# A graph attention stage that walks its blocks backwards and takes the destination rows from a stored run, spread by a scan

## The diff under test

`second_gate` multiplies the scale of its last step by `is_tail`, so that rows which are no tail are zero, and SP stores the whole block in order to the new table `x2_run`, beside the scatter. `attention_sums` takes the blocks from last to first. SP loads `x2_run` and the row `same_next` (1 where the next edge has the same destination), ACT copies the loaded rows to the `ends` tile, PE transposes them with the source rows as before, and on DVE a reversed scan over 64x512 gives every edge the row of its run's tail, with the first column of one block carried to the next. The four gathers of destination rows go away. The four gathers of source rows are issued as two before the state's four and two behind them. `ends_t` has two buffers; ACT copies only the source half.

```diff
+    x2_run = dram("x2_run", [BLOCKS * P, G * D])
...
+            def store(n, i, s):
+                sp.wait_ge(finished, n + 1)
+                hold(sp, ph.passed)
+                sp.dma_start(st["x2_run"][bass.ds(n * P, P)], flat(out[s][:])).then_inc(stored[s], 16)
...
+                    store(n - 1, i + s - 1, 1 - s)
...
+            store(BLOCKS - 1, BLOCKS // 2 - 1, 1)
+            for s in (0, 1):
+                sp.wait_ge(stored[s], 16 * (BLOCKS // 2))
...
+                    dve.wait_ge(stored[s], 16 * i)
                 steps.then(nc.vector.reciprocal(rstd[:], root[:]))
+                hold(dve, ph.passed)
+                steps.then(nc.vector.tensor_tensor(rstd[:], rstd[:], st["is_tail"][:, bass.ds(n * G, G)], ALU.mult))
                 nc.vector.tensor_tensor(out[s][:], v[s][:], bcast(rstd[:], D), ALU.mult).then_inc(finished, 1)
...
-        ends_t = ph.sb("ends_t", [P, G * P])
+        near = [ph.sb(f"near{s}", [P, G, D]) for s in (0, 1)]
+        ends_t = [ph.sb(f"ends_t{s}", [P, G * P]) for s in (0, 1)]
+        same = [ph.sb(f"same{s}", [P, G * P]) for s in (0, 1)]
...
+        def back(n):
+
+            return BLOCKS - 1 - n
+
+        @block.sync
...
+            def load_near(n, i, s):
+                if not fresh(n):
+                    sp.wait_ge(near_put, n - 1)
+                    hold(sp, ph.passed)
+                sp.dma_start(flat(near[s][:]), st["x2_run"][bass.ds(back(n) * P, P)]).then_inc(near_in[s], 16)
+
+            def load_same(n, i, s):
+                if not fresh(n):
+                    sp.wait_ge(spread, n - 1)
+                    hold(sp, ph.passed)
+                sp.dma_start(same[s][0:D, :], st["same_next"][bass.ds(back(n), 1)].broadcast_to([D, BLOCK])
+                             ).then_inc(same_in[s], 16)
+
+            def step(n, i, s, first, last):
+                if there(n + 2, BLOCKS):
+                    load_near(*ahead(n, i, s, 2))
+                    load_same(*ahead(n, i, s, 2))
+
+            for s in (0, 1):
+                load_near(s, 0, s)
+                load_same(s, 0, s)
+            over_pairs(sp, BLOCKS, step)
+
         @block.gpsimd
         def _(pool):
-            def dst_rows(s):
-                gather_rows(nc, [(ends[s][:, q, 0:D], q) for q in range(G)], st["attn_x"], dst_i[s],
-                            gathered[s], ph.passed)
-
-            def src_rows(s):
-                gather_rows(nc, [(ends[s][:, q, D:P], q) for q in range(G)], st["attn_x"], src_i[s],
-                            gathered[s], ph.passed)
+            def src_rows(s, tiles):
+                gather_rows(nc, [(ends[s][:, q, D:P], q) for q in tiles], st["attn_x"], src_i[s], gathered[s], ph.passed)
             def step(n, i, s, first, last):
                 more = there(n + 2, BLOCKS)
                 if more:
                     pool.wait_ge(indexed, n + 3)
                     pool.wait_ge(ends_turned, n + 1)
-                    dst_rows(s)
+                    src_rows(s, (0, 1))
                 pool.wait_ge(staged, n + 1)
                 if not fresh(n, 1):
                     pool.wait_ge(scattered[1 - s], 64 * last_use(i, s))
                 gather_rows(nc, [(state[s][:, q, :], q) for q in range(G)], st["attn_tab"], row_i[s], state_in[s],
                             ph.passed)
                 if more:
-                    src_rows(s)
+                    src_rows(s, (2, 3))
                 pool.wait_ge(updated, n + 1)
                 hold(pool, ph.passed)
                 for q in range(G):
@@ -2501,8 +2541,7 @@
             for s in (0, 1):
                 pool.wait_ge(indexed, s + 1)
-                dst_rows(s)
-                src_rows(s)
+                src_rows(s, range(G))
             over_pairs(pool, BLOCKS, step)
             for s in (0, 1):
                 pool.wait_ge(scattered[s], 64 * (BLOCKS // 2))
...
             def front(n):
...
-                kv = st["edge_kv"][:, bass.ds(n * G, G), :]
+                kv = st["edge_kv"][:, bass.ds(back(n) * G, G), :]
                 dve.wait_ge(qkv_copied, n + 1)
+                hold(dve, ph.passed)
...
+
+            def spread_near(n, i, s):
+
+                dve.wait_ge(ends_turned, n + 1)
+                dve.wait_ge(same_in[s], 16 * (i + 1))
+                if not fresh(n, 1):
+                    dve.wait_ge(spread, n)
+                if not fresh(n):
+                    dve.wait_ge(produced, n - 1)
+                before = 0.0 if fresh(n, 1) else ends_t[1 - s][0:D, 0:1]
+                nc.vector.tensor_tensor_scan(ends_t[s][0:D, ::-1], same[s][0:D, ::-1], ends_b[0:D, ::-1], before,
+                                             ALU.mult, ALU.add).then_inc(spread, 1)
...
             def step(n, i, s, first, last):
-                find_max(n, s, (2, 3))
+                find_max(n, s, (2,))
+                if there(n + 1, BLOCKS):
+                    spread_near(*ahead(n, i, s, 1))
+                find_max(n, s, (3,))
                 pay(n, s)
                 if there(n + 1, BLOCKS):
                     front(n + 1)
                     find_max(n + 1, 1 - s, (0, 1))
                 update(n, i, s, first)
+            spread_near(0, 0, 0)
...
+            def put_near(n, i, s):
+                act.wait_ge(near_in[s], 16 * (i + 1))
+                if not fresh(n):
+                    act.wait_ge(ends_turned, n - 1)
+                nc.scalar.activation(ends[s][:, :, 0:D], near[s][:], ACT.Copy).then_inc(near_put, 1)
...
-            def copies(n):
+            def copies(n, s):
                 act.wait_ge(ends_turned, n + 1)
-                if not fresh(n, 1):
-                    act.wait_ge(produced, n)
-                nc.scalar.activation(ends_t[:], ends_b[:], ACT.Copy).then_inc(ends_copied, 1)
+                if not fresh(n):
+                    act.wait_ge(produced, n - 1)
+                nc.scalar.activation(ends_t[s][D:P, :], ends_b[D:P, :], ACT.Copy).then_inc(ends_copied, 1)
...
                 if there(n + 2, BLOCKS):
                     stage(*ahead(n, i, s, 2))
+                    put_near(*ahead(n, i, s, 2))
...
         def _(pe):
             def front(n, i, s, first):
-                pe.wait_ge(gathered[s], 128 * (i + 1))
+                pe.wait_ge(gathered[s], 64 * (i + 1))
+                pe.wait_ge(near_put, n + 1)
                 if not first:
                     pe.wait_ge(ends_copied, n)
+                    pe.wait_ge(spread, n)
                 for q in range(G):
                     ins = nc.tensor.transpose(ends_b[:, q * P:(q + 1) * P], ends[s][:, q, :], ident[:])
                 ins.then_inc(ends_turned, 1)
@@ -2694,10 +2762,11 @@
                     pe.wait_ge(away_done, n)
                 bl.turn_keys(key_t, s).then_inc(turned, 1)
                 pe.wait_ge(ends_copied, n + 1)
+                pe.wait_ge(spread, n + 1)
                 if not first:
                     pe.wait_ge(qkv_copied, n)
                 for q in range(G):
-                    ins = nc.tensor.matmul(qkv_b[q // 2][:, q % 2 * QW:(q % 2 + 1) * QW], ends_t[:, q * P:(q + 1) * P],
+                    ins = nc.tensor.matmul(qkv_b[q // 2][:, q % 2 * QW:(q % 2 + 1) * QW], ends_t[s][:, q * P:(q + 1) * P],
                                            st["w_att"][:], start=True, stop=True)
                 ins.then_inc(produced, 1)
```

More of the change, by code:

```diff
@@ L2039, in second_gate @@
             "gathered", "near_in", "same_in", "res_in", "scattered"))
+        stored = [ph.sem(f"stored{s}") for s in (0, 1)]
         block = ph.ctx.enter_context(nc.Block())
@@ L2110, in _ @@
         def _(dve):
-            steps, steps_m = Steps(dve, chain, 1), Steps(dve, chain_m, 2)
+            steps, steps_m = Steps(dve, chain, 2), Steps(dve, chain_m, 2)
             def spread_near(n, i, s):
@@ L2451, in attention_sums @@
         state, new = ([ph.sb(f"{n}{s}", [P, G, W + H]) for s in (0, 1)] for n in ("state", "new"))
-        src_i, dst_i, row_i, put_i = ([ph.sb(f"{n}{s}", [P, G], I32) for s in (0, 1)]
-                                      for n in ("src_i", "dst_i", "row_i", "put_i"))
+        src_i, row_i, put_i = ([ph.sb(f"{n}{s}", [P, G], I32) for s in (0, 1)] for n in ("src_i", "row_i", "put_i"))
         away = [ph.sb(f"away{s}", [P, G, G * P]) for s in (0, 1)]
@@ L2461, in attention_sums @@
         old_part, new_part = ph.sb("old_part", [P, G, W]), ph.sb("new_part", [P, G, W])
-        (indexed, staged, turned, matched, away_done, ends_turned, ends_copied, produced, qkv_copied, logits, qkv_used,
+        (indexed, staged, near_put, spread, turned, matched, away_done, ends_turned, ends_copied, produced, qkv_copied, logits, qkv_used,
          logit_turned, head_max, ex_ready, ex_done, paid, summed, differences, factors, updated, chain_f, chain_b,
          chain_u) = ph.sems(
-            "indexed staged turned matched away_done ends_turned ends_copied produced qkv_copied logits qkv_used "
```

(29 more changed lines are left out.)

## The program it belongs to

```python
    x = _layernorm(x + _L1_gnn_ref(x, ..., edge_index), axis=-1)
    x = _layernorm(x + _L2_gnn_ref(x, edge_index, edge_attr_16, ...), axis=-1)
...
        row, col = (edge_index[0], edge_index[1])
        h_keys = jnp.einsum('nhd,hkd->nhk', x, Wk)
        h_queries = jnp.einsum('nhd,hkd->nhk', x, Wq)
        h_values = jnp.einsum('nhd,hvd->nhv', x, Wv)
        keys_j = W_k[:, None, :] * h_keys[col] @ wkl_w + wkl_b
        queries_i = h_queries[row]
        qk = jnp.sum(queries_i * keys_j, -1) / jnp.sqrt(jnp.float32(DK))
        seg_max = jax.ops.segment_max(qk, row, num_segments=N)
        ex = jnp.exp(qk - seg_max[row])
        seg_sum = jax.ops.segment_sum(ex, row, num_segments=N)
        alpha = ex / (seg_sum[row] + 1e-16)
        msg_j = W_v[:, None, :] * h_values[col] @ wvl_w + wvl_b
        msg_j = alpha[:, :, None] * msg_j
        aggr = jax.ops.segment_sum(msg_j, row, num_segments=N).reshape(N, HID)
```

## Where the time went without the edit

| what | value |
|---|---|
| time, median of 3 | 10484.17 us (10482.01 to 10490.02) |
| the profiled execution: time, span | 10493.91 us, 10492.2 us |
| busy share of the span: PE, DVE, ACT, POOL | 51%, 64%, 40%, 65% |
| gathers of destination rows in `attention_sums` (392) | first at 5303.8 us, last at 7264.0 us |
| attention, 6000 to 6500 us: busy PE, DVE, ACT, POOL | 354.68, 346.88, 183.43, 380.22 us |
| the same stretch: granted clock of PE, share of DMA | 0.58, 0.13 |
| one pass of `find_max` (L2547) | 686 ns, one starts 0.61 us after the other |

### Profiler output for the unedited kernel

The page is one execution under the profiler, slowest core; times in us unless marked ns, Lnnn a source line. Parts: engine busy times, 40 slices in busy tenths (PEclk is TensorE's granted clock), DMA queues, the critical chain, the costliest instruction groups (busy, mean ns, idle before and its releaser), DMA issues. The chain is left out here.

```text
span 10492.2 us, 127924 instructions
## 1 busy us (share of the span) xinstructions
PE 5386.9 (51%) x23101; PEld 4420.1 (42%) x23101; DVE 6688.5 (64%) x16290; ACT 4206.9 (40%) x10018; POOL 6856.7 (65%) x6787
## 2 busy tenths in 40 slices
PE   4220036664455556444457676776666656662222
PEld 1000035553334444222256666666666645552222
DVE  5767755556877676555566666666999945553333
ACT  1668834442235555444433333333555533331111
POOL 1767757776753333677777777776555567777777
PEclk9999987775567777555555555555666666665555
DMA  3000034442234444222211111111233244442222
GB/s 128 8 22 7 7 94 126 125 126 63 51 72 96 96 98 95 70 69 70 71 28 27 28 27 27 28 28 36 97 99 98 93 122 138 137 138 68 62 60 51
DMA packets 902118, 757.18 MB, mean 72 GB/s; under 512 B 553764, under 2 KB 644715, under 8 KB 898635
## 3 DMA queue, kind: packets, MB, share of 16 engines
q1 hardware_dynamic: 701356, 576.43, 18.4%
q0 software_dynamic: 200704, 180.15, 8.9%
HBM read 471.18 MB, written 296.54 MB: 73 GB/s over the span
## 5 line engine op out<-in xcount | busy, mean ns | idle before, releaser
L2547 DVE CUSTOM_DVE_ANT_0 att_junk<-bank,att_away 128x512 f32<-128x512 f32 x1568 | 973.6, 686 | 118.7 <-PE bank L2710 103.4
L1044 POOL DMA_INDIRECT ga_ends<-x_tab,ga_src_i x392 | 388.7, 992 | 809.1 <-PE bank L1968 417.8
L995 PE MATMUL bank<-att_payload,att_match 128*128 128x68 f32 x3136 | 630.6, 387 | 191.9 <-issue 97.0
L995 PEld LDWEIGHTS bank<-att_payload,att_match 128*128 128x128 f32 x3136 | 617.8, 302 | 228.4 <-issue 228.4
L471 POOL DMA_INDIRECT half_sorted<-ka_out_row,ka_put_i x392 | 397.1, 1013 | 285.0 <-ACT ka_put_i L604 171.9
L1044 POOL DMA_INDIRECT gb_ends<-h_tab,gb_src_i x392 | 434.5, 1108 | 149.1 <-issue 118.2
L674 POOL DMA_INDIRECT edges<-kb_out_row,kb_put_i x392 | 423.4, 1080 | 154.7 <-issue 122.2
L1482 POOL DMA_INDIRECT x_tab<-mb_run,mb_put_i x392 | 400.8, 1022 | 146.4 <-issue 99.7
L3551 PE MATMUL bank<-ident,sb_pay 128*65 128x128 f32 x392 | 109.5, 433 | 743.9 <-DVE sb_pay L3438 743.9
L1044 POOL DMA_INDIRECT sa_ends<-x_tab,sa_dst_i x392 | 390.9, 997 | 149.1 <-issue 132.5
L1044 POOL DMA_INDIRECT ma_ends<-in_x,ma_src_i x392 | 376.7, 961 | 161.7 <-issue 128.3
(11 more groups left out here) (505 smaller groups left out, 20189.6 us busy)
## 6 DMA issues: line engine op xcount, KB each, us to landing
da_agg<-attn_tab SPq DMA_DIRECT2D x98, 288.0 KB, 2.9
attn_tab<-ka_attn_start SPq DMA_DIRECT2D x24, 1152.0 KB, 29.1
x_tab<-ma_wide SPq DMA_DIRECT2D x98, 260.0 KB
ma_xn<-in_x SPq DMA_DIRECT2D x98, 256.0 KB, 3.4
h_tab<-ma_n_out SPq DMA_DIRECT2D x98, 256.0 KB
ga_same<-same_next SPq DMA_DIRECT2D x98, 256.0 KB
ga_xn<-x_tab SPq DMA_DIRECT2D x98, 256.0 KB
attn_x<-ga_n_out SPq DMA_DIRECT2D x98, 256.0 KB, 2.1
```

Of the source, the lines that this page charges most:

```text
L995: ins = self.nc.tensor.matmul(bank[:, u * w:(u + 1) * w], self.match[s][:, t, u * P:(u + 1) * P], self.payload[s][:, t, :], start=(t == 0) ...
L1044: nc.gpsimd.indirect_dma_start(dst, None, table, bass.IndirectOffsetOnAxis(ap=index[:, q:q + 1], axis=0)).then_inc(sem, 16)
L2547: ins = nc.vector.tensor_tensor_reduce(junk[h % 2][:, q, :], logit_t[h % 2][:], away[s][:, q, :], 1.0, -2.0 * BIG, ALU.subtract, ALU.max, ...
```

## Measured

Change in run time: -2.4%.

The changed kernel takes 10236.98 us (median of 8 runs, 10234.87 to 10242.37) against 10484.41 us of the kernel before in the same comparison (8 runs). That is a ratio of 0.9764, with a 95% interval of 0.9753 to 0.9774: 247 us less. The profiled execution has a span of 10247.3 us. The forecast direction was right, but the time lies 8 us under the range given.

What follows compares the result with a forecast made beforehand. POOL's issues bound an attention block at 20.25 us; afterwards DVE's 15.85 + 1.27 + 1.1 + 0.3 gives 18.5 us. Over 98 blocks 171 us are saved: 10484 - 171 = 10313, say 10315 us, range 10245 to 10390.

Steps and rivals of the forecast that it cites:

- The attention was limited by POOL's issues: Attention block: 16 indirect issues on POOL fill its 20.25 us; four fewer lower POOL's floor to 15.2 us.
- DVE is the next limit: Attention block after the change: DVE sets the pace at 18.5 us, about 1.75 us saved in each of 98 blocks.
- 15.85 us of DVE's old time: Attention block before: its 20.25 us less DVE's idle times of 3.39 and 1.01 us.
- 1.27 us for the scan: Attention, DVE: the added scan costs about 1.27 us, as the same 64x512 scan does in the second gate.
- 1.1 us of new round trip: Attention: scan, PE, ACT, DVE's copy; 3.74 us from products to copy, about 2.6 us filled, about 1.1 us idle.
- 0.3 us for small waits: Attention block: an allowance of 0.3 us for small waits, bringing the block to 18.5 us.
- The state's chain (scatter, landing, gather, update) is not the limit: Attention: the chain is estimated at 16.5 us a block, with two source gathers still covering each landing.
- The way in which the kernel might have become slower: Attention: exposed landings and new loads lengthen the scatter-to-gather loop; block 20.6 us, total about 10520 us; chance of slower 0.04.
- That the second gate would change by a few us at most: Second gate: full of POOL issues, so SP's store and a small DVE multiply stay hidden, a few us at most.

## Afterwards

### Why the prediction was right in direction and wrong in size

The forecast was 10315 us and the measured time 10236.98 us, 78 us less. The attention gave 26 us more than was forecast, and the second gate, put at nothing, gave 45 us. With either of the two as forecast the time would have stayed in the range of 10245 to 10390 us.

- **The attention was limited by POOL's issues: right, and the main cause of the outcome.** Taking four indirect gathers out of each of 98 blocks brought a block from 20.26 to 18.23 us, 197 of the 247 us. With four gathers that nobody reads put back into each block of the changed kernel, placed as in the kernel before, a block took 20.26 us again and the whole 10443.86 us instead of 10236.98 us.
- **DVE is the next limit: right.** The forecast was 18.5 us a block and 171 us saved; measured were 18.23 us and 197 us. Its terms were 15.85 us of DVE's old time, 1.27 us for the scan, 1.1 us of new round trip and 0.3 us for small waits. The first three give 18.22 us. The 0.3 us were the mis-sized term: the old 15.85 us had the small waits in it already (DVE's waits for PE's products ahead of the maxima, for ACT's factor and its pauses without a shown cause come to 1.5 us a block before and 1.6 us after), and the new wait behind the scan measured 1.15 us. With the scan left out a block took 17.09 us, so the scan lies on the path, with 1.14 us of its price visible.
- **The state's chain (scatter, landing, gather, update) is not the limit: right.** DVE waited 2.8 us in all for the state in 93 blocks. The forecast put the chain at 16.5 us a block without its terms, and no run measured it by itself; with the scan left out, at 17.09 us a block, DVE waited 0.44 us a block for the state. So it isn't far away. With six gathers instead of two between scatter and state gather it did limit, at 22.02 us a block. The way in which the kernel might have become slower, by the landing of the scatters and the new loads, did not come about: two gathers cover the landing. With all four source gathers behind the state's, and none to cover it, a block took 18.79 us.
- **That the second gate would change by a few us at most is the step that failed.** The stage had no pause in POOL's issues, so its length was taken as fixed by their number, 8 a block, and the added store and multiplication as hidden. But the gathers there took 1109 ns in the mean, and those of the attention 944 to 986 ns, and the forecast didn't ask why. In each block DVE runs a 64x512 scan over the payload (the gated rows that are summed over the edges of a run), and it reads two inputs from SBUF. Of the 784 issues of the gate, 70 began more than 0.1 us into this scan and took 1.63 us in the mean, where the others take 0.99 us. The changed code shifted DVE against POOL: in 73 of 97 blocks, against 14 before, this scan now begins 0.15 to 0.4 us behind the start of a gather, which then takes 0.94 us. The first scatter of a set now often begins near the scan's end and pays a little (1.08 us in the mean, 1.03 us before). This made the gathers 978 ns and the stage 45 us shorter. With the gate's new code alone, and the old attention, the gate became as much shorter (10451.86 us in all, 36 us less). With nothing of the change, but the payload in PSUM instead of SBUF, so that the scan had one input in each, the kernel took 10438.05 us, 50 us less, and the 66 issues that began inside the scan took 0.95 us. That the added code gave these 45 us back was luck: nothing in it was meant to move the scans.
- The page "SBUF — State Buffer" of the Trainium skill, in its section on who interferes with whom, says that a DVE instruction with two SBUF inputs contends with a GpSimd instruction that reads SBUF, through a shared read interface, and that the order of issue decides who is blocked. The trace agrees for POOL's issues that begin inside the scan: 1.63 us with both inputs in SBUF, 0.95 us with one in PSUM. In the other order it shows no wait on either side: where the scan begins 0.15 to 0.4 us behind the start of a gather, the gather takes 0.94 us and the scan 1.28 us, no longer than elsewhere.
- With the gate's 45 us and without the 0.3 us the sum would have been 10484 - 98 x 2.03 - 45 = 10240 us, against 10237 measured.

Not settled: which of the two additions, the multiplication or the store, moves the scans against the gathers. Each alone wasn't tried. The changed kernel wasn't run with a single buffer of `ends_t`, so what the second one is worth is not shown. Nor was it run with the payload in PSUM, though 57 issues inside the scan still take 1.21 us there.

### What to carry to other kernels

When an engine issues without a pause, count its issues, and then ask whether their mean is the same as elsewhere; a stage with the same instruction at 1109 ns instead of 950 ns may be held by something, and a change of phase (where one engine stands in its round when the other starts), even one that adds work, can give it back or take it. Where POOL issues indirect transfers all the time, try to let DVE's long two-input instructions read one of their inputs from PSUM: here that gave 50 us for one scan in each of 98 blocks. After taking work from the limiting engine, sum the next engine's work with the waits that are already in it, and keep something between a scatter and the gather that must wait for its landing.

### What the runs showed of the hardware that was not expected

- A POOL issue that begins inside a 64x512 scan with two SBUF inputs ends about 0.76 to 0.82 us after the scan's end, up to 1.90 us in all. With one input in PSUM it takes 0.95 us. The edge is sharp: ten gathers that began 0.06 to 0.1 us into the scan took 0.94 us, and the six that began 0.141 to 0.145 us into it took 1.89 to 1.90 us. Issues that begin ahead of the scan are not lengthened (0.94 us at 0.15 to 0.4 us ahead of it in the kernel after).
- Shorter DVE instructions do it too: issues beside 128x256 products and sums with both inputs in SBUF (0.43 us) took up to 1.24 us in the gate and 1.20 us in the attention.
- Such holds depend on phase, and phase on small things: one 128x4 multiplication and one more store a block in the second gate brought its gathers from 1109 to 978 ns.
- With no gather between scatter and state gather, POOL stood 2.3 us a block for the landing (185.6 us in 80 blocks).
- PE's granted clock in the attention went from 0.58 to 0.66 (5500 to 6900 us), between its levels of 1.2 and 2.4 GHz, while the block became shorter; the time of a block with 16 issues was the same to 0.01 us as before, at 0.59. The clock isn't what made the kernel shorter: the two runs of the changed kernel with a mean granted clock of 0.68 took 10234.87 and 10235.65 us, and those at 0.61 to 0.62 took 10236.36 to 10242.37 us.
